# Token copies into the experts' lists: four indirect transfers in flight instead of two

**Profiler page.** How to read it: one execution, slowest core, us unless ns; L and a number is a source line. 1 busy time by engine, 2 the same in 40 slices (tenths; PEclk the granted TensorE clock), 3 DMA queues, 4 the chain that set the end, 5 groups by cost and what they waited for, 6 DMA issues and landing times.

```text
span 1962.0 us, 47546 instructions
## 1 busy us (share of the span) xinstructions
PE 1718.7 (88%) x12886; PEld 1413.6 (72%) x12973; DVE 1213.0 (62%) x4593; ACT 958.1 (49%) x3035; POOL 848.2 (43%) x1072
## 2 busy tenths in 40 slices
PE   5889999999999998688888888899998788887787
PEld 2557799999999877456666666689996566665565
DVE  4553445545445577867666666667775566666667
ACT  2311144444444224445666665655554566565556
POOL 0025412222222004145555555568884555555552
PEclk9989899999999999779989999899999899899989
DMA  9901001111110301201111111178882111111111
GB/s 348 393 20 38 33 25 38 36 35 36 38 38 27 94 0 62 108 33 43 66 40 64 40 67 39 41 207 229 230 231 75 39 46 43 35 44 41 43 41 28
DMA packets 153598, 153.77 MB, mean 78 GB/s; under 512 B 17027, under 2 KB 132294, under 8 KB 153286
## 3 DMA queue, kind: packets, MB, share of 16 engines
q1 hardware_dynamic: 130404, 104.23, 16.8%
q0 software_dynamic: 22272, 47.29, 7.9%
q10 hardware_dynamic: 866, 1.58, 0.2%
HBM read 71.10 MB, written 81.94 MB: 78 GB/s over the span
## 4 chain that ended last, share of the span: by engine, by line
PE 61%; DVE 11%; issue 9%; another core or an unknown queue 9%; ACT 7%; DVEq 1%; DMA 1%; ACTq 0%; SPq 0%
PE ps_y L901 7%; ACT probs L777 5%; PE ps_y L959 4%; PE ps_up L950 4%; PE ps_y L1098 4%; PE ps_up L1085 4%; PE ps_up L1170 4%; PE ps_t L1179 4%; PE ps_rec L1055 3%; PE ps_t L919 3%; PE ps_rec L914 3%; PE ps_rec L916 3%; PE ps_t L917 3%; DVE xn_buf L1750 2%
## 5 line engine op out<-in xcount | busy, mean ns | idle before, releaser
L603 POOL DMA_INDIRECT rows_g<-ys_dram,slot x256 | 248.5, 971 | 214.9 <-DVE xn_buf L1663 78.6
L564 POOL DMA_INDIRECT xs_dram<-xn_buf,slot x256 | 247.5, 967 | 199.1 <-issue 87.9
L777 ACT ACTIVATE probs<-ps_up,xn_buf 128x256 f32<-128x256 f32 x512 | 236.4, 478 | 197.0 <-DVE xn_buf L1750 142.7
L1750 DVE TENSOR_REDUCE xn_buf<-ps_up 128x2 f32<-128x512 f32 x256 | 166.5, 686 | 217.8 <-remote 130.8
L1098 PE MATMUL ps_y<-misc,probs 128*128 128x128 f32 x1024 | 176.4, 305 | 121.6 <-ACT probs L777 96.9
L1098 PEld LDWEIGHTS ps_y<-misc,probs 128*128 128x128 f32 x1024 | 120.8, 151 | 168.1 <-ACT probs L777 136.8
L534 POOL DMA_INDIRECT ys_dram<-slots_y,row_ids x80 | 78.1, 976 | 301.8 <-DVE slots_y L1500 241.0
L901 PE MATMUL ps_y<-zeros 128*128 128x512 bf16 x660 | 193.3, 387 | 1.7
L1370 DVE SCALAR_TENSOR_TENSOR mixn<-ps_rec,cols_sb,th_r 128x16 f32<-128x16 f32 x256 | 59.7, 233 | 216.8 <-ACT th_r L661 117.4
L575 POOL COPY xn_buf<-gate 128x128 f32 x336 | 160.7, 522 | 37.0 <-PE ps_up L1170 34.5
L754 ACT COPY probsT<-ps_y 128x512 f32<-128x512 f32 x256 | 148.2, 597 | 33.4 <-remote 17.2
(11 more groups left out here) (251 smaller groups left out, 4376.0 us busy)
## 6 DMA issues: line engine op xcount, KB each, us to landing
xn_buf<-xs_dram SPq DMA_DIRECT2D x88, 256.0 KB, 3.0
xs_dram<-zeros SPq DMA_DIRECT2D x42, 512.0 KB, 5.8
ys_dram<-slots_y SPq DMA_DIRECT2D x84, 256.0 KB, 2.8
slots_x<-xs_dram SPq DMA_DIRECT2D x41, 130.0 KB
xs_dram<-zeros SPq DMA_DIRECT2D x10, 520.0 KB, 4.6
gate<-w_gate SPq DMA_DIRECT2D x1, 5120.0 KB, 15.6
down<-w_down SPq DMA_DIRECT2D x8, 640.0 KB, 4.8
w_sb<-w POOLq DMA_DIRECT2D x16, 256.0 KB, 3.1
```

Of the source, the lines that this page charges most:

```text
L564: nc.gpsimd.indirect_dma_start(xs_dram, bass.IndirectOffsetOnAxis(ap=slot[:, n, k:k + 1], axis=0), xn_tok[:, n, :], None).then_inc(scatter ...
L603: nc.gpsimd.indirect_dma_start(rows_g[:, i % 16, :], None, ys_dram, bass.IndirectOffsetOnAxis(ap=slot[:, i // TOPK1, i % TOPK1:i % TOPK1 + ...
L777: nc.scalar.activation(probs[:, a, i, :], ps_s[a][:, T * i:T * i + T], ACT.Exp, bias=negmax[:, a, i:i + 1], accum_out=sums[:, j % 4, i, a: ...
L1750: V.tensor_reduce(negmax[:, a, :], ps_s[a][:, :].rearrange("p (i t) -> p i t", i=2), AX_X, ALU.max, negate=True).then_inc(max_ready, 1)
```

**Starting point.**

- time, median of 3 runs: 1959.03 us (1956.82 to 1977.89)
- profiled execution: its own time: 1963.79 us
- profiled execution: span: 1962.0 us
- mean granted TensorE clock: 0.948
- PE busy: 1718.7 us (88%)
- DVE busy: 1213.0 us (62%)
- ACT busy: 958.1 us (49%)
- GpSimd (POOL) busy: 848.2 us (43%)

**Reference program.**

```python
    x = L0_attn_x
    xn = _layernorm(x, axis=-1)
    s = _L0_attn_ref(xn, ...)                 # lax.scan over 256 steps: an SSM and a GRU
    g = _silu(_L0_ffn_ref(xn, ...))           # 8 experts, top 2, a capacity for each expert
    x = x + s * g
    xn = _layernorm(x, axis=-1)
    s = _L1_attn_ref(xn, ...)                 # 16 heads of 64, softmax over 256
    g = _silu(_L1_ffn_ref(xn, ...))           # 160 experts, top 8, hidden size 64
    x = x + s * g

    # layer 1 experts
    top_w, top_idx = jax.lax.top_k(jax.nn.sigmoid(logits), TOP_K)
    h1 = jax.nn.silu(jnp.einsum('th,eih->eti', x, w_gate))
    h1w = h1 * combine.T[:, :, None]
    routed = jnp.einsum('eti,ehi->th', h1w, w_down)
```

**Patch.** A copy now waits for the copy four before it to land, not two before it. The landings of copies 0, 1, 2, ... are counted by sixteen semaphores in turn, which the gathers of layer 1 share: `MOVED0` is what each has counted after layer 0 (4 landings), `MOVED1` after the copies of layer 1 (20). Where the two semaphores were waited for at the end of all copies, sixteen are, on SyncE twice and on GpSimd once.

```diff
+MOVED0 = NT * 2 // 16
+MOVED1 = MOVED0 + NT * TOPK1 // 16
...
-        gathered = [sem(f"gathered{i}") for i in range(16)]
+        moved = [sem(f"rows_moved{i}") for i in range(16)]
+
+        def landed(engine, i, base):
+
+            engine.wait_ge(moved[i % 16], 16 * (base + i // 16 + 1))
+
...
-            for k in range(2):
-                sp.wait_ge(scattered0[k], 16 * NT)
+            for k in range(16):
+                sp.wait_ge(moved[k], 16 * MOVED0)
             load_unit(0)
...
-            for k in range(2):
-                sp.wait_ge(scattered[k], 16 * NT * TOPK1 // 2)
+            for k in range(16):
+                sp.wait_ge(moved[k], 16 * MOVED1)
...
                 for k in range(2):
-                    if n:
-                        pool.wait_ge(scattered0[k], 16 * n)
+                    if n >= 2:
+                        landed(pool, 2 * n + k - 4, 0)
                     nc.gpsimd.indirect_dma_start(xs0_dram, bass.IndirectOffsetOnAxis(ap=slot_to[:, n, k:k + 1], axis=0),
-                                                 xn_wide[:, n, :], None).then_inc(scattered0[k], 16)
+                                                 xn_wide[:, n, :], None).then_inc(moved[(2 * n + k) % 16], 16)
...
                     if n and k % 2 == 0:
                         pool.wait_ge(tr_done, (n * TOPK1 + k) // 2 - 3)
-                    if n or k >= 2:
-                        pool.wait_ge(scattered[k % 2], 16 * (n * (TOPK1 // 2) + k // 2))
+                    if n or k >= 4:
+                        landed(pool, n * TOPK1 + k - 4, MOVED0)
                     nc.gpsimd.indirect_dma_start(xs_dram, bass.IndirectOffsetOnAxis(ap=slot[:, n, k:k + 1], axis=0),
-                                                 xn_tok[:, n, :], None).then_inc(scattered[k % 2], 16)
+                                                 xn_tok[:, n, :], None).then_inc(moved[(n * TOPK1 + k) % 16], 16)
...
-            for k in range(2):
-                pool.wait_ge(scattered[k], 16 * NT * TOPK1 // 2)
+            for k in range(16):
+                pool.wait_ge(moved[k], 16 * MOVED1)
             pool.wait_ge(gate_loaded, 16)
...
                 if i >= 3:
-                    pool.wait_ge(gathered[(i - 3) % 16], 16 * ((i - 3) // 16 + 1))
+                    landed(pool, i - 3, MOVED1)
...
-                dve.wait_ge(gathered[(t4 % 2) * 8 + k], 16 * (m * 2 + t4 // 2 + 1))
+                dve.wait_ge(moved[(t4 % 2) * 8 + k], 16 * (MOVED1 + m * 2 + t4 // 2 + 1))
```

More of the change, by code:

```diff
@@ L262, in build @@
         gated = sem("gated")
-        scattered0 = [sem("scattered0_even"), sem("scattered0_odd")]
         gathered0 = [sem("rows0_gathered_even"), sem("rows0_gathered_odd")]
@@ L304, in build @@
         slots_ready = sem("slots_ready")
-        scattered = [sem("scattered_even"), sem("scattered_odd")]
         zeroed = sem("zeroed")
@@ L605, in _ @@
                                                  ap=slot[:, i // TOPK1, i % TOPK1:i % TOPK1 + 1], axis=0)) \
-                    .then_inc(gathered[i % 16], 16)
+                    .then_inc(moved[i % 16], 16)
         @block.scalar
```

**Effect.** The edit hardly moved the run time (+0.47%).

| | before | after |
|---|---|---|
| time, median of 38 runs each | 1961.85 us (1954.0 to 1977.89) | 1971.23 us (1963.46 to 1984.03) |
| profiled execution, span | 1962.0 us | 1980.0 us |
| mean granted TensorE clock | 0.948 | 0.940 |

The ratio of after to before is 1.0047, 95% interval 1.0033 to 1.0062: the change costs about 9 us (0.0047 x 1962), and the interval leaves out zero. The profiled execution of after is one of the slower ones, so its 18 us over that of before are more than the typical difference.

A forecast was written before the change was run, and what follows sets the result against it. The prediction took PE, in the first half of layer 1's attention, to bound the kernel, not GpSimd. Its terms summed to 0 us on the path, give or take 1 us, giving 1958.5 us, range 1951 to 1966.

The forecast's parts named there:

- the sum of 0 us on the path: End of the layer-1 copies: their slack and the added semaphore waits sum to 0 us, give or take 1 us.
- PE bounds the kernel and GpSimd does not: First half of layer 1's attention: PE paces the kernel by its matmuls and its exchange with DVE and ACT.
- at most 33 us of GpSimd's idle time: Mostly layer-1 copies: at most this idle time ends with the landing limit, most of it returning as waits for PE.
- landings account for 1.1 us in 2 waits: Layer-0 copies: landings of earlier copies end only 1.1 us of GpSimd's waits, in 2 waits.
- the strongest way to be slower: Layer-1 attention: bunched copies take DMA and SBUF access or shift PE's clock; 9 us; slower by over 1%: 0.05.
- the end of the copies has slack: After the last layer-1 copy: first slots are loaded at 1277.3 us, PE transposes them at 1281.89; 4.6 us and more.
- waiting on sixteen semaphores costs under 1 us: End of the copies: fourteen added waits on SyncE and on GpSimd fall into the slack, under 1 us.

**Why the prediction was wrong.**

The change let each copy of token rows wait for the landing of the copy four before it, where it had waited for the copy two before it. The main cause of the measured outcome, about 9 us slower (ratio 1.0047): in layer 0, copies that overlap more deeply delay the semaphore updates of PE by which the other engines learn that a matmul is done, and the recurrence, whose every step goes PE, ACT, DVE and back, waits for them; the stalls are followed by falls of PE's clock to half, which make up most of what is lost there (an estimated 18.5 of the 22.7 us by which 40 steps of the recurrence grew). Four in flight in layer 0 alone made the kernel slower by 0.73%; four in layer 1 alone made it faster by 0.35%; two in both with the new semaphores gave 0.9986 (0.9955 to 1.0016).

The step that failed is the sum of 0 us on the path. It was added up at the end of the layer-1 copies alone; the recurrence beside the layer-0 copies stands in no term of it, and all that was said of layer 0 is that landings ended 1.1 us of GpSimd's waits there. That stretch grew by 22.7 us, and the kernel with four in flight in layer 0 alone was slower by 0.73%.

The prediction's points in turn:

- That PE bounds the kernel and GpSimd does not: right, and beside the point. So was the estimate that at most 33 us of GpSimd's idle time around the layer-1 copies would go and most of it come back: it went from 199.1 to 190.6 us. The harm a transfer does need not go through its issuer's time.
- That in layer 0 landings account for 1.1 us in 2 waits, and that no more than this goes there: the row is read rightly, but the size was wrong: GpSimd's smallest gap between two copies is 0.30 us, yet the 49 waits that the profile put down to "issue" in layer 0 before the change were 23.6 us, and single ones 0.82 us. After the change the same group is 13.4 us in 44 waits, 0.30 each, and the 0.82 us gaps in the pairs are gone. So the limit of two did hold copies back, by an estimated 23.6 - 49 x 0.30 = 9 us, under another name. In layer 1 likewise the spacing of 1.7 us between pairs turned into 1.3 us. And how seldom a wait ends last says nothing of what happens when the thing it holds back runs freely.
- Bunched copies, with a shift of PE's clock, were named as the strongest way to be slower: near to what happened in kind, but placed in the attention of layer 1 and priced by 2% of its 437 us. That this gives 9 us, the measured loss, is luck. In that stage they did the opposite: the first half of the attention shrank from 424.3 to 413.6 us, and in every profile with four in flight in layer 1 it took 411 to 417 us, with two 423 to 427. The 40 recurrence steps beside the layer-0 copies, which the prediction didn't look at, went from 124.3 to 147.0 us.
- That the end of the copies has slack (4.6 us and more) and that waiting on sixteen semaphores costs under 1 us: nothing speaks against it. With two in flight and the new semaphores no cost was measured (ratio 0.9986), but the interval reaches 6 us to either side, so a cost of 1 us could not be seen.
- The range of 1951 to 1966 us missed 1971.23 us, while the change did stay within 1%, to which the prediction gave 0.91. Part of the miss is where the kernel before came to lie: its median rose from 1959.03 us over 3 runs to 1961.85 over 38. The range shifted by these 2.8 us would still end below the measured time.

How the loss comes about, as far as it is shown. The limit on copies in flight in layer 0 against what the 40 recurrence steps beside them took and how PE's updates came. An update is late here when it is recorded over 0.3 us after its matmul's end; the fifth column sums how late ACT started on PE's results (starts over 0.3 us late), which doesn't depend on the record of updates:

| in flight in layer 0 | 40 steps, us | late PE updates | their sum, us | ACT's late starts, us | granted clock |
|---|---|---|---|---|---|
| one | 100.9 for 39 steps, then a wait for the copies | 0 | 0 | 0 | 0.95 |
| two (three profiles) | 118.8, 121.5, 124.3 | 23, 27, 31 | 38.1, 33.6, 41.0 | 18.9, 18.5, 24.4 | 0.93, 0.87, 0.90 |
| four (two profiles) | 137.6, 147.0 | 30, 26 | 63.0, 56.1 | 31.9, 28.1 | 0.85, 0.78 |

Late updates are not more numerous with four in flight than with two, but later. A single copy leaves PE's updates at 0.01 us. The start of the stretch is bad under either limit: the first eight copies go back to back with two in flight as well, and there updates came up to 6.3 us late before the change, and up to 7.0 us after it, where the row has twelve copies. The two recurrence steps beside it together took 15.2 us before and 15.8 after. The difference builds up behind them, where updates came up to 1.7 us late before the change and up to 2.6 us after it.

There the wait for a landing works as a brake. Alone in flight, a copy's sixteen semaphore steps arrive 2.1 to 2.3 us after its issue. With two in flight, pairs went every 3.04 us; with one in flight, where a lone copy waits for a lone copy, the next started 2.55 us after it. So landings took longer when copies overlapped, by this estimate about 0.5 us longer, and held GpSimd back each time. The record doesn't show the late steps of those landings themselves: of each copy's sixteen it holds 6 to 10 on average where copies overlap, and these came within 2.9 us. With a limit of four the brake hardly acts (0.3 us in one wait). The Trainium skill, in "DMA: Bandwidth & Descriptors", section "Anatomy of one DMA — SWDGE (gpsimd) path", says that the fixed cost of such a transfer is mostly completion latency and puts it at about 2 us; the 2.3 us of a lone copy here agree.

The second part of the loss is PE's clock. It is the larger part. In the 40 steps PE does the same matmuls (710 records in both profiles), yet was busy 112.8 us before and 130.7 after, with the granted clock at 0.90 and 0.78. The records have it at full (2.4 GHz) or half (1.2 GHz) and nothing between. In the profile after, it fell six times in the stretch, each time during or just after a step in which PE had stood idle behind a late update, and once down it could stay there although PE was busy; the longest fall is the second of these windows of PE, and the first is the time just before it, with the idle steps:

```profile
core 0: us, PE busy (x), PEclk, DMA share, GB/s
...
200.50:211.20 10.70, 9.14 (x66) 1.00 0.09 31
211.20:231.70 20.50, 20.28 (x81) 0.50 0.08 26
```

Much of what PE is busy with is filler: matmuls on zeros that the kernel's `keep_warm` puts between the step's own (L906 after the change). In the second window they are 12.15 of the 20.28 us. They take twice as long at half clock. Of one step at half clock and one at full, from PE's timeline of after:

```profile
194.56 1.87 PE L906 MATMUL ps_y<-zeros 128*128 128x512 bf16 x4
...
196.51 1.01 PE L906 MATMUL ps_y<-zeros 128*128 128x512 bf16 x2
...
198.46 1.02 PE L906 MATMUL ps_y<-zeros 128*128 128x512 bf16 x4
...
199.46 0.59 PE L906 MATMUL ps_y<-zeros 128*128 128x512 bf16 x2
```

So a step at half clock is full of PE's work, 2.9 us of it filler, and part of what a fall costs here may be the price of the filler. What falls would cost, and how many there would be, with less of it was not tried.

Steps 21 to 55 of the recurrence sorted by clock and by whether an update came late:

| | full clock, none late | full clock, one late | half clock, none late |
|---|---|---|---|
| before (two in flight) | 2.48 us (20 steps) | 3.31 us (10) | 4.18 us (1) |
| after (four in flight) | 2.47 us (12) | 4.67 us (5) | 4.51 us (6) |

Steps that lie across a change of clock, and the two at half clock with a late update, are left out. In four of the last six steps an update is missing from the record; the other two took 4.6 us, so the length is not that of hidden late updates. From these, an estimate of the 22.7 us: the time at half clock rose from 23.9 to 64.9 us, and a step of 4.5 us at half clock would take 2.47 at full, so 41.0 x (1 - 2.47/4.51) = 18.5 us; the late steps at full clock cost 5 x (4.67 - 2.47) = 11.0 us instead of 10 x (3.31 - 2.48) = 8.3 us, 2.7 more. Together 21.2 us. How long a fall lasts varies by itself, though: in the profile with four in flight in layer 0 alone the clock fell six times too, the first five in the same steps, but the last two falls lasted 10.2 and 3.4 us and not 20.5 and 17.1, and the 40 steps took 137.6 us and not 147.0. By the same reckoning its clock accounts for 17.1 x (1 - 2.47/4.51) = 7.7 of the 13.3 us over before. The Trainium skill, "TensorE: Matmul & The Clock Gate", Part 1, says that the ratio of the clock gate takes only two values, half and full; the clock records of these runs agree.

Two attempts to spread the copies while four were allowed did not help. With each copy tied to its step, late updates summed to no more than before the change (40.1 us), but PE was at half clock for 89.1 us, and the 40 steps took 153.0 us (ratio 1.008, 1.0053 to 1.0107); with a fill of 0.54 us on GpSimd after each pair, 128.4 us (ratio 1.0083, 1.0052 to 1.0113). So it is shown that overlap of copies causes the late updates (none with one in flight, a sum of 34 to 41 us with two and 56 to 63 with four), and that layer 0 is where the change loses. That the falls of the clock come of the stalls is read from their order in time; no run took the one without the other. It is not shown that spacing alone, with four allowed, would avoid the loss, since both attempts at it lost. Nor is it shown by what path a copy delays PE's update (or the true end of the matmul, which the trace only models), why the clock stayed down so long with copies tied to the steps, nor what made the version with pauses slower beyond its recurrence.

The gain in layer 1 was measured but not explained. With four in flight PE waited less for the softmax: its waits for ACT before the transposes of probabilities went from 35.7 us before to 19.3 us in the first half of the attention with four in layer 1 alone, and the granted clock from 0.93 to 0.97, although the late updates of PE there summed to more (721 us against 617, over those that can be paired with their matmul). The copies now go mostly in rows of four, with gaps of 2 to 3 us between their starts behind a row. That these gaps are what helps was not tried.

**What to carry to other kernels.**

A limit on transfers in flight can protect other engines, as in layer 0 here, so before it is raised, look at the chains beside it that pass a semaphore in every step: is the waiting engine started when the producer is done, or microseconds later? Compare the gaps between two issues with the smallest gap, and not with the releaser's name, to see how often a limit acts. In a loop that lives on short exchanges, price a stall with the clock that follows it. And try such a change by layer: here one half lost 0.73% and the other gained 0.35%.

**What was not expected of the hardware.**

- PE's semaphore updates came 0.01 us after the matmul's modelled end wherever indirect copies didn't overlap, also beside the 80 experts' copies of layer 0, which go one at a time (no late update, 495.88 us for 199 steps); beside overlapping copies they came up to 7.0 us late.
- Only PE's updates were seen held up: in the 40 steps none of ACT's updates (93 to 107 in the record of each profile) or DVE's (156 to 232) came over 0.06 us after its instruction. In the step shown above ACT's update after th_r reached PE and DVE in 0.1 to 0.2 us while three of PE's were 1.2 to 2.2 us late.
- The record of semaphore updates has holes where copies overlap: with one in flight all sixteen landing steps of all 64 copies are in it, with two or four 6 to 8 of sixteen on average.
- Copies on 128 rows issue every 1.26 us back to back, each with 0.96 us on GpSimd, but alone one takes 2.3 us to land, so with two in flight pairs went every 3.04 to 3.13 us where the issue alone would take 2.52.
- A fall of the clock can outlast the stall that led to it: PE was busy 20.28 of 20.50 us, and still at half clock. With one copy in flight the wait for the first unit sent it down at 229 us, and after the wait (304 us) it stayed down until 362 us with PE busy all the time.
